# Mamba block with patch embedding and expert layer: one scan and one GpSimd product per piece for both directions, dt*u formed before its transposes, skip term and residual written into the sums by ScalarE

**Profile.** The page is one execution under the profiler, slowest core; times in us unless marked ns, Lnnn a source line. Parts: engine busy times, 40 slices in busy tenths (PEclk is TensorE's granted clock), DMA queues, the critical chain, the costliest instruction groups (busy, mean ns, idle before and its releaser), DMA issues.

```text
span 71.3 us, 1899 instructions; the slowest of 8 cores (70.0 to 71.3 us)
## 1 busy us (share of the span) xinstructions
PE 66.4 (93%) x793; PEld 49.1 (69%) x793; DVE 35.1 (49%) x78; ACT 32.6 (46%) x101; POOL 22.8 (32%) x32
## 2 busy tenths in 40 slices
PE   5999898999999999999999999997999999999930
PEld 2336543798786688877877777876437999799910
DVE  1000034339486779998995869822554272002220
ACT  2400039755939199749989801000220099650000
POOL 5000001000530918789999896810000000000000
PEclk9999999999999999999999999999999999999999
DMA  0797999999997200000000000000000000000001
GB/s 4 181 241 171 266 243 229 282 261 356 466 397 272 109 17 5 0 0 9 0 5 9 0 0 9 0 0 0 0 0 0 0 9 0 0 0 0 0 0 33
DMA packets 1450, 6.37 MB, mean 89 GB/s; under 512 B 178, under 2 KB 566, under 8 KB 1186
## 3 DMA queue, kind: packets, MB, share of 16 engines
q1 hardware_dynamic: 1392, 6.21, 29.5%
q10 hardware_dynamic: 50, 0.04, 0.5%
HBM read 6.19 MB, written 0.06 MB: 88 GB/s over the span
## 4 chain that ended last, share of the span: by engine, by line
PE 76%; DMA 10%; DVE 5%; ACT 2%; issue 2%; SPq 1%; DVEq 0%; ACTq 0%
PE P L347 11%; PE P L360 10%; DMA xw_s<-in_xw 10%; PE P L497 8%; PE P L475 6%; PE P L240 5%; PE P L276 5%; PE P L329 4%; PE P L488 3%; PE P L372 3%; PE P L305 3%; PE P L199 3%; PE P L231 2%; PE P L321 2%; PE P L208 2%; PE P L366 2%
## 5 line engine op out<-in xcount | busy, mean ns | idle before, releaser
L829 POOL TENSOR_TENSOR h<-h,C_s 128x456 f32<-128x456 f32 (+1 forms) x17 | 17.7, 1063 | 3.8 <-DVE h L706 3.6
L706 DVE TENSOR_TENSOR_SCAN h<-a,P 128x456 f32<-128x456 f32 (+1 forms) x18 | 16.8, 982 | 2.2 <-ACT a L584 1.5
L584 ACT ACTIVATE a<-P,Aneg 128x148 f32<-128x148 f32 x48 | 13.8, 430 | 3.0 <-PE P L321 3.0
L199 PE MATMUL P<-zeros 128*128 128x512 bf16 x38 | 11.9, 448 | 0.9 <-POOL zeros L793 0.9
L347 PE MATMUL P<-diagB,duT 38*64 38x114 f32 (+1 forms) x288 | 8.3, 253 | 0.0
L199 PEld LDWEIGHTS P<-zeros 128*128 128x128 bf16 x38 | 3.9, 112 | 5.9 <-issue 3.1
L360 PE MATMUL P<-h,s 128*64 128x152 f32 (+1 forms) x104 | 8.0, 291 | 0.0
L347 PEld LDWEIGHTS P<-diagB,duT 38*64 38x64 f32 x288 | 6.6, 132 | 1.8 <-issue 1.8
L508 ACT ACTIVATE rstd<-mv,eps 76x1 f32<-76x1 f32 x3 | 0.9, 295 | 15.0 <-DVE mv L631 15.0
L360 PEld LDWEIGHTS P<-h,s 128*64 128x64 f32 x104 | 5.9, 136 | 1.5 <-issue 1.1
L497 PE MATMUL P<-w_s,hid 128*76 128x192 f32 x36 | 6.1, 328 | 0.0
(11 more groups left out here) (114 smaller groups left out, 81.6 us busy)
## 6 DMA issues: line engine op xcount, KB each, us to landing
w_s<-in_w SPq DMA_DIRECT2D x2, 1728.0 KB, 17.6
xw_s<-in_xw SPq DMA_DIRECT2D x2, 402.0 KB, 5.6
wmin_s<-in_w_min SPq DMA_DIRECT2D x1, 576.0 KB, 10.1
fuse_s<-in_w_fuse SPq DMA_DIRECT2D x1, 432.0 KB, 10.8
win_s<-in_w_in SPq DMA_DIRECT2D x1, 291.8 KB, 8.2
wide_s<-in_wide SPq DMA_DIRECT2D x1, 171.0 KB
s<-in_consts SPq DMA_DIRECT2D x1, 139.0 KB, 7.4
wxp_s<-in_w_xp SPq DMA_DIRECT2D x1, 114.0 KB, 10.7
```

The costliest lines, as they stand in the source:

```text
L199: mm(P[bank][:, 0:BANK], lhsT=zeros[:].broadcast_to([128, 128]), rhs=zeros[:].broadcast_to([128, BANK]), start=True, stop=True)
L584: last = A(a[:, :, t, :, 1:], src[:, :, :, 1:], ACT.Exp, scale=Aneg[:, t:t + 1])
L706: V.tensor_tensor_scan(h[:, r, t0:t0 + m].rearrange("p t k -> p (t k)"), a[:, r, t0:t0 + m].rearrange("p t q l -> p (t q l)"), b_bank(n, r ...
L829: G.tensor_tensor(part, part, C_s[:, r, g0:g0 + m].rearrange("p g (o k) -> p g o k", o=1) .broadcast_to([128, m, 2, TOK]), ALU.mult).then_ ...
```

**Timings so far.**

| | us |
|---|---|
| time, median of 3 runs (lowest to highest) | 73.03 (72.84 to 73.47) |
| the profiled execution: its time / its span | 73.05 / 71.3 |
| spans of the 8 cores | 70.0 to 71.3 |
| TensorE busy / VectorE / ScalarE / GpSimd | 66.4 / 35.1 / 32.6 / 22.8 |
| first decays start (ScalarE) | 24.77 |
| first scan starts | 26.01 |
| last scan ends | 46.01 |
| output projection done, layer norms begin | 50.29 |

**Task.**

```python
def _mamba(x, in_w, conv_w, conv_b, xproj_w, dt_w, dt_b, A_log, Dp, out_w):
    xz = x @ in_w.T
    xc, z = jnp.split(xz, 2, axis=-1)            # 384 channels each
    ...                                          # causal convolution with 4 taps
    u = jax.nn.silu(xconv)
    proj = u @ xproj_w.T
    dtx, Bm, Cm = jnp.split(proj, [dt_rank, dt_rank + n], axis=-1)   # n = 16 states
    dt = jax.nn.softplus(dtx @ dt_w.T + dt_b)
    A = -jnp.exp(A_log)
    dA = jnp.exp(dt[..., None] * A)
    dBu = dt[..., None] * Bm[:, :, None, :] * u[..., None]
    def step(h, inp):
        dA_t, dBu_t, C_t = inp
        h = dA_t * h + dBu_t
        y = jnp.einsum('bdn,bn->bd', h, C_t)
        return (h, y)
    ...
    y = ys.transpose(1, 0, 2) + u * Dp
    y = y * jax.nn.silu(z)
    return y @ out_w.T
...
out_f = _mamba(x_f, *mparams)
out_b = jnp.flip(_mamba(jnp.flip(x_b, axis=1), *mparams), axis=1)
mo = (out_f + out_b) @ bm_out_w.T + bm_out_b
h = mo + x                                       # then the layer norm
```

**Patch.**

- A piece now covers both directions in one scan (912 or 608 elements), over two neighbouring PSUM banks, and in one GpSimd product. The order inside a piece is direction, channel half, state, token; the decays and the inputs are laid out alike. The last piece's product is still split between GpSimd and VectorE.
- For chunks 1 and 2, GpSimd multiplies dt by u before the transposes; TensorE transposes `du` and VectorE copies the result. Before, u and dt were both transposed and multiplied afterwards. Chunk 0 keeps the old way.
- ScalarE writes u*D into `Y` and the residual into `mo`; the three diagonal matrices of D, the matmuls with them and the one with the residual go.
- B for the diagonals is transposed from `proj` and not projected again from u. The copies of C go from VectorE to ScalarE, the copy of `uT` for chunks 1 and 2 goes, and softplus of these chunks is on VectorE instead of partly on GpSimd. The last rows of C are spread early, once.
- The gate of z is made after all of u. All output projections and the third fused weight have other places in TensorE's order.

```diff
-C_PARTS = [(6, 0, 3), (7, 3, 3), (6, 6, 2), (2, 6, 2)]
+C_PARTS = [(6, 0, 0, 3), (7, 0, 3, 3), (5, STOK, 6, 2)]
...
-FILL = {"loads": 10, "x1": 1, "ln1": 8, "xT": 2, "xfb": 2, "softplus": 2, "duT": 1, "ln2": 11, "t2T": 1}
-B_EARLY = 6
+FILL = {"loads": 10, "x1": 1, "ln1": 8, "xT": 2, "xfb": 2, "proj": 3, "softplus": 1, "ln2": 11, "t2T": 1}
+B_FIRST, B_EARLY = 2, 6
...
-        uT = sb("uT", [128, CHUNKS, GROUP, 128])
+        du = sb("du", [128, CHUNKS - 1, UW])
+        uT = sb("uT", [128, GROUP, 128])
         duT = sb("duT", [128, CHUNKS, GROUP, 128])
-        a = sb("a", [128, 2, TILES, GROUP, LEN])
-        h = sb("h", [128, 2, TILES, TOK])
+        a = sb("a", [128, TILES * STOK])
+        h = sb("h", [128, TILES * STOK])
...
-        P = [ctx.enter_context(nc.psum_tensor(f"P{i}", [128, BANK], f32)) for i in range(8)]
+        PB = [ctx.enter_context(nc.psum_tensor(f"PB{i}", [128, 2 * BANK], f32)) for i in range(2)]
+        P = [PB[i // 2][:, i % 2 * BANK:(i % 2 + 1) * BANK] for i in range(4)]
...
-        DUP_BANK = [4, 5, 4]
-        UT_BANK = [4, 3]
-        DTT_BANK = [0, 7]
-        Y = [P[6][:, 0:STOK], P[6][:, STOK:2 * STOK], P[7][:, 0:STOK]]
-        mo = P[5][0:TOK, 0:DIM]
-        UP_BANK = [[4, 5], [0, 2], [1, 3]]
-        DOWN = [P[i][0:TOK, 0:DIM] for i in (6, 7, UP_BANK[0][0])]
+        DUP_BANK = [4, 7, 4]
+        UT, DTT, DUT = P[4][:, 0:GROUP * 128], P[0][:, 0:GROUP * 128], P[7][:, :]
+        FUSE = [P[4][:, 2 * STOK:2 * STOK + DIM], P[7][:, 0:DIM], P[4][:, 2 * STOK:2 * STOK + DIM]]
+        Y_BANK, Y_AT = [6, 6, 4], [0, STOK, 0]
+        Y = [P[Y_BANK[c]][:, Y_AT[c]:Y_AT[c] + STOK] for c in range(CHUNKS)]
+        mo = P[7][0:TOK, 0:DIM]
+        UP_BANK = [[4, 7], [0, 2], [1, 3]]
+        DOWN = [P[i][0:TOK, 0:DIM] for i in (6, 5, UP_BANK[0][0])]
...
-        def b_bank(n, r):
-
-            return P[n % 2 * 2 + r]
+        def piece(buf, n):
+
+            t0, m = tiles(n)
+            return buf[:, t0 * STOK:(t0 + m) * STOK]
+
+        def b_both(n):
+
+            size = PIECES[n][2] * 2 * TOK
+            return PB[n % 2][:, BANK - size:BANK + size]
...
-            def b_back(c):
+            def back(dst, src):
 
                 for i in range(GROUP):
                     for r in range(2):
-                        last = mm(P[1][64 * r:64 * r + 64, i * STATE:(i + 1) * STATE],
-                                  lhsT=u[:, c, (r * GROUP + i) * LEN:][:, 0:64], rhs=wxp_s[:, c, STATE:2 * STATE],
-                                  start=(c == 0 and i == 0), stop=(c == CHUNKS - 1), skip_group_check=True)
-                if c == CHUNKS - 1:
-                    last.then_inc(s["BT_full"], 1)
-
-            def back(bank, at, src, c):
+                        last = mm(dst[64 * r:64 * r + 64, i * 128:(i + 1) * 128],
+                                  lhsT=src[:, (r * GROUP + i) * LEN:][:, 0:64], rhs=ident, start=True, stop=True)
+                return last
+
+            def step(c):
+
+                mm(DT[c], lhsT=wdt_s[:, c * 128:(c + 1) * 128], rhs=proj[:, 0:STOK],
+                   start=True, stop=True).then_inc(s["dt_full"], 1)
+
+            def b_back():
 
                 for i in range(GROUP):
                     for r in range(2):
-                        col = (at * GROUP + i) * 128
-                        last = mm(P[bank][64 * r:64 * r + 64, col:col + 128],
-                                  lhsT=src[:, c, (r * GROUP + i) * LEN:][:, 0:64], rhs=ident, start=True, stop=True)
-                return last
+                        last = mm(BT[64 * r:64 * r + 64, i * STATE:(i + 1) * STATE],
+                                  lhsT=proj[0:2 * STATE, (r * GROUP + i) * LEN:][:, 0:64], rhs=ident[0:2 * STATE, STATE:2 * STATE],
+                                  start=True, stop=True)
+                last.then_inc(s["BT_full"], 1)
...
+            def fill_c(i, g):
+
+                bank, at, g0, m = C_PARTS[i]
+                rows_c = slice(C_ROWS[i % 2], C_ROWS[i % 2] + 2 * STATE)
+                for side in range(HALVES):
+                    col = C_ROWS[i % 2] + side * NH + g0 + g
+                    last = mm(P[bank][64 * side:64 * side + 64, at + g * STOK:at + (g + 1) * STOK],
+                              lhsT=ident[rows_c, col:col + 1].broadcast_to([2 * STATE, 64]), rhs=proj[rows_c, 0:STOK],
+                              start=(g == 0), stop=(g == m - 1), skip_group_check=True)
+                if g == m - 1:
+                    last.then_inc(s[f"c_full{i}"], 1)
...
             project(0)
-            back(UT_BANK[0], 0, u, 0).then_inc(s["uT_full"], 1)
-            pe.wait_ge(s["sz_made"], 1)
-            b_back(0)
+            back(UT, u[:, 0]).then_inc(s["uT_full"], 1)
             project(1)
-            b_back(1)
             project(2)
-            b_back(2)
-            back(UT_BANK[1], 0, u, 1)
-
+            keep_clock("proj", 7)
             pe.wait_ge(ld["dt"], 16)
             pe.wait_ge(s["proj_made"], 1)
-            for c in range(CHUNKS):
-                mm(DT[c], lhsT=wdt_s[DT_ROW:, c * 128:(c + 1) * 128], rhs=proj[DT_ROW:],
-                   start=True, stop=True).then_inc(s["dt_full"], 1)
...
-            back(UT_BANK[1], 1, u, 2).then_inc(s["uT_full"], 1)
+            step(0)
+            b_back()
+            step(1)
+            step(2)
...
+            def scan_in(n):
+
+                c, g0, m = PIECES[n]
+                if n >= 2:
+                    pe.wait_ge(s["h_made"], n - 1)
+                if g0 + m > B_EARLY:
+                    pe.wait_ge(s["diag_late"], 1)
+                size = m * TOK
+                for j in range(2):
+                    for q in range(GROUP):
+                        for r in range(2):
+                            for i in range(HALVES):
+                                dst = b_both(n)[64 * i:64 * i + 64, (2 * r + j) * size:(2 * r + j + 1) * size]
+                                seq = slice(64 * r, 64 * r + LEN)
+                                last = mm(dst.rearrange("p (g t) -> p g t", g=m)[:, :, q * LEN:(q + 1) * LEN],
...
+                last.then_inc(s["b_full"], 1)
...
+            def sum_states(n, r0, sides):
+                c, _, m = PIECES[n]
+                if (n, r0 + sides) == (NP - 1, 2):
+                    pe.wait_ge(s["p_made_dve"], 1)
+                else:
+                    pe.wait_ge(s["p_made_pool"], n + 1)
+                dst = Y[c].rearrange("p (r t) -> p r t", r=2)[:, r0:r0 + sides]
+                parts = piece(h, n).rearrange("p (r j g k) -> p r j g k", r=2, j=2, g=m)[:, r0:r0 + sides]
+                for g in range(m):
+                    for j in range(2):
+                        last = mm(dst[64 * j:64 * j + 64], lhsT=stack, rhs=parts[:, :, j, g],
+                                  start=False, stop=(n == LAST[c] and g == m - 1), skip_group_check=True)
+                last.then_inc(s["y_full"], sides)
+
...
+            pe.wait_ge(ld["fuse"], 16)
+            pe.wait_ge(s["uT_made"], 1)
+            fuse_out(0)
             keep_clock("softplus", 7)
             for g in range(3):
                 fill_c(0, g)
                 fill_c(1, g)
...
             pe.wait_ge(s["dt_made"], 1)
-            back(DTT_BANK[0], 0, dt, 0).then_inc(s["dtT_full"], 1)
-            pe.wait_ge(s["uT_made"], 1)
+            back(DTT, dt[:, 0]).then_inc(s["dtT_full"], 1)
+            pe.wait_ge(s["wf0_made"], 1)
             dup_dt(0)
-            keep_clock("duT", 1)
-            pe.wait_ge(s["diagB_made"], 1)
+            pe.wait_ge(s["sp_r_made"], 1)
+            for g in range(C_PARTS[2][3]):
+                fill_c(2, g)
+            pe.wait_ge(s["sz_made"], 1)
+            pe.wait_ge(s["diag_first"], 1)
+            pe.wait_ge(s["duT_made"], 1)
             scan_in(0)
-            pe.wait_ge(s["c_made0"], 1)
-            for g in range(C_PARTS[2][2]):
-                fill_c(2, g)
-            pe.wait_ge(s["uT_made"], 2)
-            pe.wait_ge(s["sp_r_made"], 2)
+            pe.wait_ge(s["c_made1"], 1)
+            pe.wait_ge(s["du_made"], 1)
+            for c in range(1, CHUNKS):
+                last = back(DUT[:, (c - 1) * GROUP * 128:c * GROUP * 128], du[:, c - 1])
+            last.then_inc(s["du_full"], 1)
+            pe.wait_ge(s["diag_early"], 1)
+            pe.wait_ge(s["sp_r_later"], 1)
             scan_in(1)
-            pe.wait_ge(s["dt_made"], 2)
-            pe.wait_ge(s["c_made1"], 1)
-            back(DTT_BANK[1], 0, dt, 1)
-            back(DTT_BANK[1], 1, dt, 2).then_inc(s["dtT_full"], 1)
-            pe.wait_ge(s["diagB_late"], 1)
             scan_in(2)
-            pe.wait_ge(s["diagD_made"], CHUNKS)
-            pe.wait_ge(s["c_made2"], 1)
-            open_y(0)
-            open_y(1)
-            sum_states(0, 0, 2)
+            pe.wait_ge(s["duT_later"], 1)
             dup_dt(1)
             scan_in(3)
+            pe.wait_ge(s["a_made"], LAST[0] + 1)
+            fuse_out(2)
+            dup_dt(2)
+            scan_in(4)
```

(250 more changed lines are left out.)

61 lines of the change are left out of this document (19 added, 42 removed).

**Forecast.** It took TensorE's instruction stream as the bound from first scan to output projection. That projection finishing near 47.1 us instead of 50.3, less 0.3 us for hand-overs, gave 73.0 - 2.8 = 70.2 us, between 69.2 and 71.7.

**After the run.** Change in run time: -3.9%.

| | before | after |
|---|---|---|
| time, median of 4 runs (lowest to highest), us | 73.16 (72.84 to 73.47) | 70.39 (69.83 to 70.70) |
| ratio, 95% interval | | 0.961 (0.954 to 0.969) |
| profiled execution: time / span, us | 73.05 / 71.3 | 69.83 / 68.0 |
| start of the first to start of the second layer norm's statistics, us | 40.95 | 38.12 |
| busy: TensorE / VectorE / ScalarE / GpSimd, us | 66.4 / 35.1 / 32.6 / 22.8 | 61.3 / 34.2 / 33.3 / 20.6 |

The kernel is 2.8 us faster. The two spans differ by 3.3 us, but 0.7 us of that is the images' landing, which lets the first layer norm start at 9.36 us in one trace and at 8.64 us in the other. The fourth line leaves it out.

The account below looks back on a forecast made before the run.

Parts of the forecast that it names:

- the one that it put first: From first scan (26.0 us) to finished output projection (50.3 us), TensorE's instruction stream binds; VectorE and GpSimd follow close behind.
- The matmuls taken from the chain, 2.1 us: On TensorE's chain: skip-term matmuls (0.71 + 0.46 us), late spreading of C's last rows (0.66) and residual (about 0.3) go.
- ahead of the scans little changes: Before the scans: fewer TensorE transposes and projections, but C's copies go to ScalarE and three softplus steps to VectorE.
- the bound of 46.2 us for TensorE's packed work: Output projection's end: TensorE's own packed work would allow 46.2 us, against 47.1 forecast and 50.3 before.
- The start of the first scan, forecast 0.2 us earlier: On VectorE: first scan starts at 25.8 us; the stretch before the change began with it at 26.0.
- The fused scans, 1.1 us: On VectorE: about 126 ns of each scan is fixed, so nine fewer scans save 1.1 us.
- The fused products, 1.8 us: On GpSimd: some 230 ns of each product is fixed, so eight fewer products save 1.8 us.
- 1.96 us for a scan of 912 elements and 2.05 us for a product: A double piece should cost about 1.96 us on VectorE and 2.05 us on GpSimd.
- 44.2 + 0.5 + 2.2: GpSimd's last product ends near 44.2 us; last sums 0.5 and three projections 2.2 finish the output projection near 47.1.
- 50.3 - 47.1 - 0.3: Output projection finished near 47.1 us instead of 50.3, less 0.3 us for hand-overs: 2.8 us taken from 73.0.
- The 0.3 us taken off for coarser hand-overs: Deduction of 0.3 us from the gain, for hand-overs between engines coarser by a factor of two.
- The way to a slower time: Late du start (0.6 us beyond the gain) and VectorE waiting 0.4 us per piece: about 74.0 us; slower, chance 0.03.

**Why the prediction was right, and which of its steps missed.**

**The forecast and the main cause.** The forecast was 70.2 us, the time is 70.39. The main cause is the one that it put first: TensorE's list between the first scan's input and the output projection had a single wait in it, of 0.4 us, and was made shorter, from 24.87 to 20.92 us of busy time. With 3.0 us put back into the changed kernel's list (skip term and residual as matmuls, the early spreading of C's last rows and the first fused weight among the scans), the time between the first and the second layer norm rose by 2.09 us, from 38.12 to 40.21; before the change it was 40.95. So 2.1 of the 2.8 us are these 3.0 us of TensorE's list. Another 0.42 us was gained ahead of the first scan, which starts 16.23 us behind the first layer norm's statistics instead of 16.65. The last 0.3 us was not taken apart. TensorE's list was then still 1.0 us shorter than before the change, mostly by the late, second spreading of C's last rows (0.66 us), which was not put back.

**The matmuls taken from the chain, 2.1 us.** Right in kind, too large in size. Taken out of the kernel before, with nothing else changed, they shortened the time between the norms by 1.0 us: ScalarE's new writes lay between decays that a scan waited for, and the last scan started no earlier (35.88 us behind the first statistics, against 35.89). Only what was taken behind the last piece's input, 0.66 + 0.32 us, counted. In the changed kernel, skip term and residual back on TensorE (its busy time rose from 20.92 to 22.34 us) cost 0.57 us, since TensorE waits for GpSimd at the end and took part of it up.

**What the prediction did not count.** It said that ahead of the scans little changes. But two jobs moved there, the first fused weight (0.85 us) and the last rows of C (0.66 us), into the place of the transposes of u and of the second projection of B. Back among the scans these two alone cost 1.5 us (from 38.69 to 40.21), all of their length, as each stood ahead of an input that a scan waited for. They were in its sum only through the bound of 46.2 us for TensorE's packed work. Work that only moves ahead of the scans can be worth as much as work that leaves TensorE's list for good, or more; both had to be named. The start of the first scan, forecast 0.2 us earlier, came 0.42 us earlier.

**The fused scans, 1.1 us: missed.** The step was that 1089 ns for 456 elements and 768 ns for 304 leave 126 ns fixed, which each of nine scans saves. Back to back the rows overlap: ten scans of half a piece, whose rows add up to 10.2 us, took 9.42 us where five whole ones took 9.26, so 0.03 us each. The Trainium skill, Perfetto Trace Analysis, section Optimizing Scalar/DVE Operations, says of VectorE and ScalarE that profiled latency is about twice the engine's own overhead, as the half for the write acknowledgement overlaps with the next instruction. The trace agrees in kind; its 0.03 us is less than the half of 126 ns.

**The fused products, 1.8 us: mis-sized, and given back.** By the length of its rows a product has 230 ns fixed. By the start-to-start time it is 0.14 us: splitting the products alone cost 0.97 us for seven more. The Trainium skill, Perfetto Trace Analysis, section GPSIMD Engine Instruction, advises the spacing of starts for just this reason, as a GpSimd row's span is unreliable; here the two differ by 0.09 us. And a product over both directions can start only when both are scanned. With scans and products split again, GpSimd started on the second piece 0.95 us sooner and the time between the norms was 38.14 us against 38.12. The fusion as a whole is worth nothing in this kernel.

**Why the number held all the same.** The time was added up from whole pieces after the change, not from the savings. It took 1.96 us for a scan of 912 elements and 2.05 us for a product; from one start to the next they took 1.95 to 1.97 and 2.08 us. The 1.96 was luck: two rows of 1089 ns less the fixed 126 ns make 2.05 us, and only the overlap of the rows, which the prediction did not reckon with, brings it down. Two sums are also off by a little: 44.2 + 0.5 + 2.2 is 46.9 and not 47.1, and 50.3 - 47.1 - 0.3 is 2.9 and not 2.8.

**Who binds after.** Forecast right: GpSimd, whose products run without a gap from 29.05 us to the last sums at 43.08. The prediction had its last product at 44.2 us and the projection's end at 47.1; they came at 43.8 and 46.7, with the images 0.7 us sooner than in the trace before. Reckoned from the same landing both are 0.3 to 0.4 us later than forecast. The 0.3 us taken off for coarser hand-overs, which came from no row, made this good; that is luck too.

**The way to a slower time,** a late start of the later chunks and VectorE waiting 0.4 us at each piece, did not come: VectorE waited 0.8 us for TensorE in all nine pieces, and dt*u was made on GpSimd in 0.84 us while TensorE made the first piece's input.

**What to carry to other kernels.**

Where one engine's list has no gap in the chain, count what leaves the list and what moves out of the bound stretch alike, and put each back by itself: here 3.0 us of TensorE's work was worth 2.1 us, and halving the number of vector instructions nothing. Ask of each item whether anything waits for what stands behind it. Take an instruction's fixed cost from the start-to-start times of instructions that run back to back, not from the difference of two row lengths. Before two instructions are fused, set the saved fixed cost against the half piece for which the next engine waits longer; the two can cancel.

**What the runs showed of the hardware that was not expected.**

TensorE's granted clock fell on single cores, in most runs of one kernel and none of the others. The changed kernel with 3.0 us of TensorE's work moved back behind the first piece's input had four timed executions. In one all cores ran at 0.99 or more of full speed and took 69.5 to 71.0 us. In the other three, one or two cores, different ones each time and on either die, had a mean granted clock of 0.86 to 0.87 and took 77.2 to 79.6 us, while the rest took 69.3 to 71.1. A mean of 0.87 fits, as an estimate, with about a quarter of the span spent at the lower of the two levels, 1.2 GHz. Those executions left no trace, so where the clock fell isn't known. What the undisturbed trace shows is that TensorE waits twice for 0.66 us within 2.5 us, ahead of the first piece's input, where the fused weight and C's last rows had filled the time. None of the other kernels had such a core (the lowest mean clock of any was 0.975), though the changed one has single waits of 0.8 and 1.0 us later on. Whether the pair of waits is the cause was not tried.

A value that ScalarE writes into PSUM is not by itself one that matmuls add to. With ScalarE's writes put into the kernel before, the output was off by 13%; the changed kernel, which sets the start flag only on the first matmul of each bank when it spreads C and dt, keeps what ScalarE wrote. The Trainium skill, PSUM — Partial Sum Buffer, section The four PSUM rules, has the mechanism: only TensorE's instructions change the status bits, a start flag clears them for the whole bank in the partitions that the matmul writes, and the next matmul without the flag overwrites where the bit is clear. The two kernels agree with that, though setting the flags alone otherwise was not tried.
